# One-hot operands compared against numbers held in PSUM, and bucket slots added as a tree

**Profiler page.** How to read it: one execution, slowest core, us unless ns; L and a number is a source line. 1 busy time by engine, 2 the same in 40 slices (tenths; PEclk the granted TensorE clock), 3 DMA queues, 4 the chain that set the end, 5 groups by cost and what they waited for, 6 DMA issues and landing times. The chain is left out here.

```text
span 2456.5 us, 39160 instructions
## 1 busy us (share of the span) xinstructions
PE 2094.9 (85%) x11379; PEld 1129.3 (46%) x11379; DVE 1850.1 (75%) x3710; ACT 1467.7 (60%) x2278; POOL 1234.2 (50%) x1056
## 2 busy tenths in 40 slices
PE   0677368889898994999999998799999999999975
PEld 0334156664565562444444445345555554555422
DVE  8669988876333334998998995599999999999823
ACT  2569779970211222444444442599999999999822
POOL 0671056641674003333333310588888888888630
PEclk9758789989899996999999999999999999999988
DMA  3310010010223324433333330432222222222000
GB/s 129 138 27 7 0 52 0 0 56 1 79 57 101 100 86 135 138 91 98 91 88 96 95 53 30 125 108 73 78 75 74 77 72 75 74 76 73 22 0 21
DMA packets 81551, 170.18 MB, mean 69 GB/s; under 512 B 17378, under 2 KB 43221, under 8 KB 80449
## 3 DMA queue, kind: packets, MB, share of 16 engines
q0 software_dynamic: 35840, 98.88, 14.9%
q1 hardware_dynamic: 45624, 70.25, 8.6%
HBM read 144.93 MB, written 23.98 MB: 69 GB/s over the span
## 5 line engine op out<-in xcount | busy, mean ns | idle before, releaser
L754 PE MATMUL e_two_ps<-w,e_first 128*128 128x512 bf16 x1408 | 420.1, 380 | 0.1
L529 POOL DMA_INDIRECT sorted_records<-edge_record,slot_row x160 | 209.3, 1308 | 123.7 <-POOLq L654 60.2
L754 PE MATMUL e_two_ps<-w,e_first_low 128*128 128x512 bf16 x704 | 267.3, 380 | 0.0
L1601 POOL TENSOR_TENSOR e_first_low<-e_first 128x1024 bf16<-128x1024 f32 x88 | 250.1, 2842 | 21.9 <-DVE e_first L1792 21.9
L1606 POOL TENSOR_TENSOR e_msg_low<-e_act 128x1024 bf16<-128x1024 f32 x88 | 225.6, 2564 | 56.3 <-DVE e_act L1804 54.9
L571 PE MATMUL pairs_ps<-cell_high,src_hot 128*128 128x144 bf16 x1180 | 167.3, 229 | 88.1 <-POOL cell_rest L589 52.1
L1438 ACT ACTIVATE u_msg<-u_t,slot_record 128x128 f32<-128x128 f32 x528 | 172.9, 391 | 101.0 <-DVE u_t L1477 92.8
L2097 POOL DMA_INDIRECT e_got<-src_table,e_idx x176 | 186.6, 1060 | 70.5 <-issue 35.4
L1357 POOL DMA_INDIRECT u_got<-up_table,u_idx x176 | 168.5, 957 | 76.6 <-issue 43.3
L1403 PE MATMUL u_sum_ps<-u_msg,u_hot 128*125 128x512 f32 x352 | 189.6, 620 | 15.5 <-DVE u_msg L1494 14.3
L754 PEld LDWEIGHTS e_two_ps<-w,e_first 128*128 128x128 bf16 x1408 | 134.4, 98 | 148.7 <-issue 2.2
(11 more groups left out here) (336 smaller groups left out, 5339.1 us busy)
## 6 DMA issues: line engine op xcount, KB each, us to landing
conv_w<-in_L_gnn_basis_dram SPq DMA_DIRECT2D x8, 1024.0 KB
sorted_records<-pairs SPq DMA_DIRECT2D x5, 1408.0 KB, 10.9
edge_record<-in_edge_floats_dram SPq DMA_DIRECT2D x2, 3125.0 KB
later_w<-in_L_gnn_W_dram SPq DMA_DIRECT2D x6, 1024.0 KB
attr_parts<-h SPq DMA_DIRECT2D x22, 256.0 KB, 2.2
e_attrT<-attr_parts SPq DMA_DIRECT2D x44, 128.0 KB
e_dst_all<-dst_row SPq DMA_DIRECT2D x44, 125.0 KB
pairs<-in_edge_floats_dram SPq DMA_DIRECT2D x1, 3125.0 KB
```

What stands on the lines that cost most here:

```text
L529: pg.nc.gpsimd.indirect_dma_start(out=pg.sorted, out_offset=bass.IndirectOffsetOnAxis(ap=pg.slot_row[:, j:j + 1], axis=0), in_=pg.edge_rec ...
L754: last = nc.tensor.matmul(out, lhsT, rhs, start=(n == 0), stop=(n == len(pairs) - 1))
L1601: nc.gpsimd.tensor_tensor(first_low[:, r % 2, 2 * u:2 * u + 2, :], full, upper(full), ALU.subtract).then_inc(low1, 1)
```

**Old kernel.**

| what | us |
|---|---|
| median of three executions | 2456.34 |
| the profiled execution: its own time | 2458.2 |
| span of its profile | 2456.5 |
| slots: passes of L347, L348, L350 on VectorE | 6.83 + 12.60 + 6.82 |
| ordering, first to last one-hot | about 72 to 258 |
| scatter by GpSimd (L529), beside the ordering | from 77.6, one each 1.49 |
| coefficients, then build | build from about 319 to 538 |
| VectorE's fp32 copy out of PSUM: 236 columns (L487), 500 (L690) | 0.404, 0.680 |

**Computes.**

```python
coef = comp[etypes]                       # per edge: 4 bases, two convolutions
m = coef[:, 0, None] * hb[0][src]
for b in range(1, basis.shape[0]):
    m = m + coef[:, b, None] * hb[b][src]
agg = jax.ops.segment_sum(m * norm[:, None], dst, num_segments=n)
```

**Change tried.** The numbers that VectorE's one-hots are compared with are turned on TensorE into bf16 words in PSUM, in both loops: the lane numbers 0 to 255 in ordering, and in build 640 bf16 words whose bits are 0x3F80 plus the source number; the source of each pair becomes such a word too. The third weight operand is made by VectorE as a one-hot of its own, not by ScalarE as a copy. In build the second one-hot of every fourth item is VectorE's, not ScalarE's. The slot of an edge is found by 40 operations, one for each bucket, and a tree of additions in place of two passes and a reduction.

```diff
-    pg.bucket_slot = room[0:EP, used:used + rank].rearrange("p (j b) -> p j b", b=BUCKETS)
+    pg.bucket_slot = room[0:EP, used:used + rank].rearrange("p (b j) -> p b j", b=BUCKETS)
...
-            link(nc.vector.tensor_tensor(rank[:, :, :], rank[:, :, :], over_j(shift[0:EP, :]), ALU.add))
-            link(nc.vector.tensor_tensor(pg.bucket_slot[:, :, :].rearrange("p j b -> p b j"), rank[:, :, :],
-                                         mine[:, :, :], ALU.mult))
-            link(nc.vector.tensor_reduce(slot[:, :], pg.bucket_slot[:, :, :], AX.X, ALU.add))
+            for b in range(BUCKETS):
+                last = nc.vector.scalar_tensor_tensor(out=pg.bucket_slot[:, b, :], in0=rank[:, b, :],
+                                                      scalar=shift[0:EP, b:b + 1], in1=mine[:, b, :],
+                                                      op0=ALU.add, op1=ALU.mult)
+            link(last)
+            left = BUCKETS
+            while left > 2:
+                half = left // 2
+                link(nc.vector.tensor_tensor(pg.bucket_slot[:, 0:half, :], pg.bucket_slot[:, 0:half, :],
+                                             pg.bucket_slot[:, left - half:left, :], ALU.add))
+                left -= half
+            link(nc.vector.tensor_tensor(slot[:, :], pg.bucket_slot[:, 0, :], pg.bucket_slot[:, 1, :], ALU.add))
...
# order_pairs
+        lane_words = lane_ps[:, :].bitcast(BF16)
+        lane = lane_words[0:EP, 0:2 * P]
...
+            for n in range(2):
+                last = nc.tensor.transpose(lane_words[:, n * P:(n + 1) * P], number[:, n, :], pg.ident16[:, :])
...
+                    pe.wait_ge(third_hot, STRIDE * i + n + 1)
...
-                    for c in range(3):
+                    for c in range(2):
                         last = nc.scalar.activation(weight_hot[:, s, c, :], lane_hot[:, s, :], ACT.Copy,
...
-                    nc.vector.tensor_scalar(lane_hot[:, s, :], pg.iota_lane[0:EP, 0:P],
+                    nc.vector.tensor_scalar(lane_hot[:, s, :], lane[:, 0:P],
...
-                    nc.vector.tensor_scalar(tile_hot[:, s, :], pg.iota_lane[0:EP, :],
+                    nc.vector.tensor_scalar(tile_hot[:, s, :], lane[:, 0:PT],
...
-                        last = nc.vector.tensor_scalar(key_hot[:, s, c, :], pg.iota_lane[0:EP, 0:P],
+                        last = nc.vector.tensor_scalar(key_hot[:, s, c, :], lane[:, 0:P],
...
+                    nc.vector.tensor_scalar(weight_hot[:, s, 2, :], lane[:, 0:P],
+                                            pg.pair_lane[:, bass.ds(j, 1)], pg.weight_part[:, 2, bass.ds(j, 1)],
+                                            ALU.is_equal, ALU.mult).then_inc(third_hot, 1)
...
-            link(nc.vector.tensor_copy(pg.pair_src[:, :], part_i[:, 2, :]))
+            src_name = pg.pair_src[:, :].bitcast(I32)
+            link(nc.vector.tensor_scalar(src_name, part_i[:, 2, :], NAMED, None, ALU.add))
+            link(nc.vector.tensor_scalar(src_name, src_name, 16, None, ALU.arith_shift_left))
...
# build_pairs
+        names = names_ps[:, :].bitcast(BF16)[:, 0:PW]
...
+            for sb in range(NB):
+                last = nc.tensor.transpose(names[:, sb * P:(sb + 1) * P], named[:, sb, :], pg.ident16[:, :])
...
-            with act.Fori(0, NI // 2) as i:
-                for h in range(2):
+            with act.Fori(0, (NI - 2) // ROUND) as i:
+                for turn in range(DVE_TURN):
+                    operand(ROUND * i + turn, turn % 2, DVE_TURN * i + turn + 1)
...
-                nc.vector.tensor_scalar(src_hot[:, h, 0, :], pg.iota_src[:, :],
-                                        pg.pair_src[:, bass.ds(2 * g, 1)], None, ALU.is_equal).then_inc(first_hot, 1)
+                for k in range(2 if turn == DVE_TURN else 1):
+                    last = nc.vector.tensor_scalar(src_hot[:, h, k, :], names,
+                                                   pg.pair_src[:, bass.ds(2 * g + k, 1)], None, ALU.is_equal)
+                last.then_inc(first_hot, 1)
```

More of the change, by code:

```diff
@@ L47 @@
 COEFS = 2 * BASES
+NAMED = 0x3F80
 STRIDE = 20
@@ L398, in order_pairs @@
         slots_ps = ctx.enter_context(nc.psum_tensor("pair_slots_ps", [P, 3, 512], FP32))
-        lanes_hot, keys_hot, weights_hot, free, zeroed, placed, comp_in, chain = (
+        number = pg.sb("pair_number", [P, 2, P], BF16, ctx)
+        lane_ps = ctx.enter_context(nc.psum_tensor("pair_lane_ps", [P, 512], FP32))
+        lane_words = lane_ps[:, :].bitcast(BF16)
+        lane = lane_words[0:EP, 0:2 * P]
+        numbered, turned = (ctx.enter_context(nc.semaphore(f"pair_{n}")) for n in ("numbered", "number_turned"))
+        lanes_hot, keys_hot, weights_hot, third_hot, free, zeroed, placed, comp_in, chain = (
             ctx.enter_context(nc.semaphore(n)) for n in (
-                "pair_lanes_hot", "pair_keys_hot", "pair_weights_hot", "pair_hot_free", "pair_zeroed", "pair_placed",
+                "pair_lanes_hot", "pair_keys_hot", "pair_weights_hot", "pair_third_hot", "pair_hot_free", "pair_zeroed", "pair_placed",
                 "pair_comp_in", "pair_chain"))
@@ L421, in _ @@
             pe.sem_inc(free, 4)
+            pe.wait_ge(numbered, 1)
+            for n in range(2):
+                last = nc.tensor.transpose(lane_words[:, n * P:(n + 1) * P], number[:, n, :], pg.ident16[:, :])
+            last.then_inc(turned, 1)
             pe.wait_ge(zeroed, 1)
@@ L470, in link @@
                 dve.wait_ge(chain, done[0])
+            for n in range(2):
+                last = nc.vector.tensor_scalar(number[:, n, :], pg.lane_no[:, 0:1].broadcast_to([P, P]), float(n * P),
+                                               None, ALU.add)
+            last.then_inc(numbered, 1)
+            dve.wait_ge(turned, 1)
             with dve.Fori(0, EC // STRIDE) as i:
@@ L536, in build_pairs @@
     nc = pg.nc
-    ROUND = 4
+    ROUND, DVE_TURN = 4, 3
     with ExitStack() as ctx:
@@ L543, in build_pairs @@
         ps = [ctx.enter_context(nc.psum_tensor(f"pairs_ps{h}", [P, 6, 256], FP32)) for h in range(2)]
+        lane_i = pg.sb("pairs_lane_i", [P, 1], I32, ctx)
+        named_i = pg.sb("pairs_named_i", [P, NB], I32, ctx)
+        named = src_off[:, :].bitcast(BF16).rearrange("p (b a) -> p b a", b=NB)
+        names_ps = ctx.enter_context(nc.psum_tensor("pairs_names_ps", [P, 512], FP32))
+        names = names_ps[:, :].bitcast(BF16)[:, 0:PW]
+        name_chain, names_made, names_turned = (
+            ctx.enter_context(nc.semaphore(f"pairs_{n}")) for n in ("name_chain", "names_made", "names_turned"))
         first_hot, off_made, second_hot, cells_made, used, added = (
@@ L558, in _ @@
             pe.sem_inc(used, 2)
-            with pe.Fori(0, NI // 2) as i:
-                for h in range(2):
[L561 to L577, removed]
+            pe.wait_ge(names_made, 1)
@@ new lines, in _, with products @@
+            for sb in range(NB):
+                last = nc.tensor.transpose(names[:, sb * P:(sb + 1) * P], named[:, sb, :], pg.ident16[:, :])
+            last.then_inc(names_turned, 1)
+            def products(g, h, turn, second):
+                pe.wait_ge(cells_made, g + 1)
+                pe.wait_ge(added, g + 1)
+                for k in range(2):
+                    if k == 0:
+                        pe.wait_ge(first_hot, g + 1)
+                    elif turn != DVE_TURN:
+                        pe.wait_ge(second_hot, second)
+                    for sb in range(NB):
+                        hot = src_hot[:, h, k, sb * P:(sb + 1) * P]
+                        nc.tensor.matmul(ps[h][:, sb, 0:(COEFS + 1) * CELL], hot,
+                                         high[:, h, k, :, :].rearrange("p n d -> p (n d)"),
+                                         start=(k == 0 and sb % 2 == 0), stop=False)
+                        last = nc.tensor.matmul(ps[h][:, sb, 0:COEFS * CELL], hot,
+                                                rest[:, h, k, :, :].rearrange("p n d -> p (n d)"),
+                                                start=False, stop=(k == 1 and sb in (1, 3, 4)))
+                last.then_inc(used, 1)
@@ L579, in _ @@
+            with pe.Fori(0, (NI - 2) // ROUND) as i:
+                for turn in range(ROUND):
+                    products(ROUND * i + turn, turn % 2, turn, DVE_TURN * i + turn + 2)
+            for turn in range(2):
+                products(NI - 2 + turn, turn, turn, DVE_TURN * (NI - 2) // ROUND + turn + 2)
         @block.gpsimd
@@ L596, in _, with operand @@
             act.sem_inc(second_hot, 1)
-            with act.Fori(0, NI // 2) as i:
[L598 to L606, removed]
+            act.wait_ge(names_turned, 1)
+            def operand(g, h, second):
+                act.wait_ge(second_hot, second)
+                nc.scalar.activation(src_off[:, :], pg.iota_src[:, :], ACT.Abs,
+                                     bias=pg.minus_src[:, bass.ds(2 * g + 1, 1)]).then_inc(off_made, 1)
+                act.wait_ge(off_made, second)
```

(33 more changed lines are left out.)

**Forecast.** Ordering and build, ahead of everything else, were taken to carry the change, with GpSimd's work holding VectorE up. Slots -7, ordering -5 and build -40, together about -52, gave 2405 us; range 2345 to 2455.

**After the run.** About level: a run takes 0.39% more time than it did.

The kernel takes 2466.38 us after the change (median of 10, 2460.73 to 2471.19) against 2456.36 before (2452.66 to 2460.31): a ratio of 1.0039 with a 95% interval of 1.0027 to 1.0052. It is slower by 0.4%, small but clear of the spread, where 2405 us had been forecast. The profiled execution took 2474.2 us, its span 2472.5.

What follows compares the result with a forecast made beforehand.

Steps and rivals of the forecast that it cites:

- slots -7: Slot finding before ordering: 26.3 us of passes become some 40 short operations and a tree, about 19 us.
- ordering -5: Ordering's 160 columns: about 186 us falls to 176 to 200, about 5 us less.
- build -40: Build: an item falls from 1.83 to 1.48 us, 0.35 x 116, about 40 us less.
- free of the scatter: Ordering: with numbers in PSUM, GpSimd's scatter no longer holds VectorE up, so columns cost 1.25 us at most throughout.
- 1.25 us a column at most, probably nearer 1.1: Ordering: VectorE's column with a fifth one-hot, summed as 0.80 + 0.12 + 0.08 + 0.25 us.
- one hold on VectorE: Ordering: GpSimd's work explains both VectorE's 340 ns lane one-hots and its 30.9 us idle in front.
- PSUM's price: VectorE's 16-bit reads of PSUM: estimated 0.5 ns a column, between bounds of 0.2 and 1.04.
- The feared way to slower: PSUM read at 1.04 ns whatever the type: ordering +83, build 1.85, about 2530 us; slower overall given 0.17.

**Why the prediction was wrong.**

It forecast 2405 us, a gain of 52 us in three terms: slots -7, ordering -5, build -40. Slots gave -5.3 and build -24.7; ordering gave +25.7 in place of -5. Two stretches for which it had no term cost time too: the stretch between ordering and build, where the 640 source numbers are now made, +3.5, and code behind build that nobody had touched, about +9. These sum to +8.6 of the +10.0 us measured; the rest is within what one execution differs from another.

**The main cause of the outcome is ordering, and in it the third weight operand on VectorE.** With that operand alone back on ScalarE the kernel took 2434.68 us and ordering 199.0 in place of 223.2; with all of ordering as it was, 2426.88 and 194.9. Behind GpSimd's scatter a column (one of the 160 rounds) took 0.86 us before, at the pace of ScalarE's three copies; with five one-hots VectorE sets the pace, at 1.196 us with no idle time. Beside the scatter, where VectorE was to win this back, a column takes 1.60 us (1.56 before). So the 73 columns behind the scatter pay 0.34 us more each, some 24.5 us, and the others win nothing.

**The step that failed is "free of the scatter".** The forecast reasoned that GpSimd's work stretches VectorE's one-hots, that numbers in PSUM take VectorE out of that, and that a column then costs the same with the scatter as without, "1.25 us a column at most, probably nearer 1.1". The first two parts hold. Beside the scatter the 128-wide lane one-hot fell from 340 to 280 ns, its length after the scatter (276). The price of a column was nearly right too: with the scatter's transfers left out every column took 1.196 us, and ordering 194.6, inside the forecast 176 to 200. But with the scatter it took 223.2. VectorE's longer one-hots were only part of what held columns up; its idle time in front of lane one-hots, 30.9 us in 90 before, was the other. The profile line of these one-hots said so, naming TensorE's return of buffers as what ended most of it, and the forecast put both down to one hold on VectorE. With one-hots of full speed 18.2 us of it stay. These two profile lines of VectorE from 100 to 190 us show it, first with the scatter, then without:

```profile
L503 DVE TENSOR_SCALAR pair_tile_hot<-pair_lane_ps,pair_tile 125x236 bf16<-125x236 bf16 x56 | 18.6, 331 | 0.0
```

```profile
L502 DVE TENSOR_SCALAR pair_tile_hot<-pair_lane_ps,pair_tile 125x236 bf16<-125x236 bf16 x76 | 25.6, 337 | 0.0
```

The one-hot lasts as long in both, and there are 56 against 76.

The forecast's sum for ordering was loose besides. It took the one-hots to end at about 258 us, 186 us after the first; the last one starts at 263.5, so they take 192. And the middle of its own 176 to 200 us is 2 us above 186, not 5 below.

**What holds the buffers' return is shown in part.** TensorE isn't late in starting: with the scatter as without, it starts a column 0.06 us after the last of its key one-hots. But the notice that a buffer is free reaches VectorE late. Here a column's last products, as the profile has them, end at 161.74 us, and VectorE starts on that buffer again at 166.18:

```profile
160.94 0.80 PE L456 MATMUL pair_slots_ps<-pair_tile_hot,pair_weight_hot 125*128 125x236 bf16 x3
161.00 1.19 POOL L558 DMA_INDIRECT sorted_records<-edge_record,slot_row  x1 [0.30 <-issue]
...
165.48 1.19 POOL L558 DMA_INDIRECT sorted_records<-edge_record,slot_row  x1 [0.30 <-issue]
...
166.18 0.28 DVE L501 TENSOR_SCALAR pair_lane_hot<-pair_lane_ps,pair_lane 125x128 bf16<-125x128 bf16 x1 [0.24 <-PE pair_slots_ps L456]
```

Where VectorE waits, this takes about 4.5 us (4.3 in the kernel before), and with five buffers about 6.4. In the trace's semaphore records the notices of the slow columns, all 53 recorded, land 0.53 to 0.60 or 1.25 to 1.34 us after GpSimd starts a transfer; in the kernel before, and with five buffers, they keep to the same two moments. With the transfers left out every notice lands within 0.06 us of the end of its column's products. So the wait is tied to GpSimd's transfers, and not to VectorE's speed. Why the notices come so late stays open, also whether the products themselves end later than the profile says, since it models their ends. The ring's depth (1.61 us a column with a fifth buffer), the number of notices (1.60 with half as many), the third weight (1.54 with it on ScalarE) and the place of the numbers (1.56 with SBUF numbers and three copies) don't remove it.

Nor does TensorE's granted clock set it. Without the scatter, columns took 1.196 us at 1.2 GHz as at 2.4. With it, the clock was at 1.2 GHz from 83.6 to 87.0 us while columns still took 1.20; they slowed from 88.0 us on, some 10 us after the scatter began, and then the clock stood at 2.4 GHz until 93.8. Its share (1.00 is 2.4 GHz) is the third number from the end:

```profile
83.60:87.00 3.40, 3.14 (x15) 1.17 (x13) 3.40 (x15) 2.08 (x6) 2.56 (x3) 0.50 0.43 132
88.00:93.80 5.80, 3.02 (x20) 1.24 (x19) 3.86 (x16) 2.08 (x6) 4.58 (x5) 1.00 0.19 43
```

**PSUM's price was right.** No row had shown a 16-bit read of PSUM; the forecast took 0.5 ns a column. After the change 128 columns take 278 ns and 236 take 332: 54 ns for 108 columns, 0.5 ns. The Trainium skill, "VectorE: DVE Perf Modes", section "The perf-mode tier table (the rule you actually need)", puts a bf16 tensor_scalar in the 4x tier from SBUF and in the 2x tier at most when an operand lies in PSUM. This trace agrees for PSUM, where 0.5 ns a column is half of the fp32 copies' 1.04; from SBUF the 0.2 measured is about a fifth of it. The feared way to slower, 1.04 ns a column, didn't come. Yet PSUM costs where nothing else holds VectorE: with three copies on ScalarE in both, ordering took 199.0 us with PSUM numbers and 194.9 with SBUF numbers.

**Build was mis-sized.** The forecast had 1.83 to 1.48 us an item, so -40 us; it came to 1.61 and -24.7. ScalarE's passes went out of the way as forecast, and VectorE became the busiest engine (172 of 195 us). The forecast added five one-hots of 0.5 and four additions of 0.85 per four items, 5.9 us, and no wait. The trace has 6.44. Where nothing holds VectorE, an addition follows 0.46 us after its one-hot and the next one-hot 0.82 us after the addition, 5.6 us in all, less than forecast; the other 0.9 us is waiting, 0.44 in front of one addition, until TensorE's product is there, and 0.2 each in front of two others. The sum left out every wait.

**Nine microseconds behind build weren't thought of.** Without the third copy ScalarE's loop in ordering, unrolled for 20 columns, is shorter by two instructions for each, 40 in all, and all later code of that engine moved. With forty idle one-element copies put back, and nothing else, the kernel took 2457.01 us, as before the change (ratio 0.9997, 0.9987 to 1.0007). Of these 9.4 us, 6.9 lie in the last layer's loop: once in each pass of four groups ScalarE comes 0.1 us late, so GpSimd's product starts 0.08 us ahead of VectorE's operation instead of 0.01 us behind it, and VectorE's 1.22 us become 2.89. There are 11 such long operations after and 2 before. The Trainium skill, "SBUF — State Buffer", section "SBUF: two separate sides", says that GpSimd and a VectorE operation with two SBUF inputs share a port pair which whoever starts first holds for its whole instruction. The trace agrees: VectorE takes 2.89 against 1.22 us by which of the two came first, and GpSimd's product 1.90 against 2.97. That ScalarE's 40 instructions are what counts, and neither what they do nor when the layer begins, is borne out by all eight kernels: the layer began between 1507 and 1546 us, and this stretch took 825.6 to 825.7 us in the four kernels with two copies and no pad, 818.7 to 818.9 in the other four. Why a moved loop comes 0.1 us late isn't shown. The other 2.5 us weren't isolated.

**What to carry to other kernels.**

When an engine waits for a buffer beside another engine's work, making that engine's operations faster need not free it: remove the other work once, or find what ends the wait, before counting its idle time as won. When work is moved off a saturated engine, add up the receiving engine's column by start-to-start times in a stretch where nothing else disturbs; here 0.86 us became 1.196, and the forecast's sum, 1.1 to 1.25, had said so. A change of instruction count can shift unrelated loops, here by 6.9 of 2466 us, so a small result is told from the stages that were changed, and a pad that restores the count is a cheap control.

**What the runs showed of the hardware that was not expected.**

- Beside an indirect scatter of one transfer each 1.49 us, a ring of VectorE, ScalarE and TensorE that took 1.196 us a column takes 1.60, though no operation of VectorE is longer (lane one-hots 280 ns, 281 without the scatter). TensorE's notices of free buffers land only at two moments of GpSimd's transfers, about 0.56 and 1.3 us after the start of one, and some 4.5 us after the products that they report. Around a pause of the scatter of 2.78 us columns were back at 1.20 us, until some 10 us after it resumed. GpSimd's transfers on both sides of the pause, and VectorE, whose lane one-hots mark the columns, after the change:

```profile
134.60 1.19 POOL L558 DMA_INDIRECT sorted_records<-edge_record,slot_row  x1 [0.30 <-issue]
138.57 1.20 POOL L558 DMA_INDIRECT sorted_records<-edge_record,slot_row  x1 [2.78 <-issue]
```

```profile
134.54 0.28 DVE L501 TENSOR_SCALAR pair_lane_hot<-pair_lane_ps,pair_lane 125x128 bf16<-125x128 bf16 x1 [0.51 <-PE pair_slots_ps L456]
135.75 0.28 DVE L501 TENSOR_SCALAR pair_lane_hot<-pair_lane_ps,pair_lane 125x128 bf16<-125x128 bf16 x1
136.94 0.28 DVE L501 TENSOR_SCALAR pair_lane_hot<-pair_lane_ps,pair_lane 125x128 bf16<-125x128 bf16 x1
138.14 0.28 DVE L501 TENSOR_SCALAR pair_lane_hot<-pair_lane_ps,pair_lane 125x128 bf16<-125x128 bf16 x1
```

- A tenth of a microsecond more than doubles an operation: where the two start together in the last layer, VectorE's takes 1.22 us when it starts 0.01 us ahead of GpSimd's, and 2.89 when it starts 0.08 us behind.
